# Two graph attention layers in one stage each, with a running softmax over chunks of 32 edge tiles

**Profile.** One profiled execution on the slowest core, in us unless ns is written; L12 is line 12 of the kernel. 1 busy time (PEld: TensorE's weight loads), 2 busy tenths in 40 slices (PEclk: granted clock), 3 DMA queues, 4 the chain that ended last, 5 costly groups with the idle time before them and its releaser, 6 DMA issues. The chain is left out here.

```text
span 8631.0 us, 98234 instructions
## 1 busy us (share of the span) xinstructions
PE 3824.8 (44%) x22250; PEld 3488.0 (40%) x22250; DVE 3289.7 (38%) x8047; ACT 2043.3 (24%) x3881; POOL 4689.7 (54%) x5007
## 2 busy tenths in 40 slices
PE   3333332463666666566433333433333544444356
PEld 2333332352556555566322323422322443343246
DVE  4223224776444444776322222322222311111475
ACT  1000000583333333897100000000000200000077
POOL 2666564350666666232466666466666266666344
PEclk8666666796666666877655555655555655555589
DMA  5555554341444444554111111111111233333244
GB/s 155 166 162 166 160 164 128 102 151 36 126 125 129 125 125 125 177 195 139 43 45 44 45 45 44 45 45 44 45 45 44 47 90 86 87 91 88 61 131 137
DMA packets 973175, 864.30 MB, mean 100 GB/s; under 512 B 350004, under 2 KB 837256, under 8 KB 972808
## 3 DMA queue, kind: packets, MB, share of 16 engines
q1 hardware_dynamic: 798344, 452.32, 18.3%
q0 software_dynamic: 159744, 356.39, 15.1%
q10 hardware_dynamic: 14976, 54.53, 1.8%
HBM read 669.20 MB, written 193.56 MB: 100 GB/s over the span
## 5 line engine op out<-in xcount | busy, mean ns | idle before, releaser
L773 POOL DMA_INDIRECT sum_rows<-tab_row,sum_idx x1664 | 1574.4, 946 | 631.4 <-issue 560.8
L392 PE MATMUL l_pK<-l_winr,l_hotT 128*128 128x128 f32 (+2 forms) x4992 | 999.7, 363 | 1784.4 <-ACT l_hotT L434 996.3
L910 DVE TENSOR_TENSOR acc<-acc,sum_pA 128x128 f32 x4160 | 990.8, 288 | 1937.7 <-DMA att<-in_L_gnn_a_r 896.9
L392 PEld LDWEIGHTS l_pK<-l_winr,l_hotT 128*128 128x128 f32 x4992 | 953.6, 294 | 1870.9 <-issue 1461.8
L807 PE MATMUL sum_pA<-sum_hot,sum_rows 128*128 128x128 f32 x3328 | 772.6, 426 | 1679.9 <-DMA sum_rows<-tab_row,sum_idx 1640.8
L807 PEld LDWEIGHTS sum_pA<-sum_hot,sum_rows 128*128 128x128 f32 x3328 | 719.6, 328 | 1732.9 <-issue 869.5
L374 POOL DMA_INDIRECT l_rows<-tab_ax,l_idx x832 | 816.1, 981 | 316.3 <-issue 257.9
L374 POOL DMA_INDIRECT l_rows<-tab_qv,l_idx x832 | 789.0, 948 | 316.2 <-issue 268.9
L374 POOL DMA_INDIRECT l_rows<-tab_wh,l_idx x832 | 787.4, 946 | 316.2 <-issue 283.4
L807 PE MATMUL sum_pA<-sum_hot,sum_wrow 128*128 128x128 f32 x4992 | 723.4, 305 | 358.3 <-DVE sum_hot L261 238.6
L807 PEld LDWEIGHTS sum_pA<-sum_hot,sum_wrow 128*128 128x128 f32 x4992 | 662.2, 214 | 408.4 <-issue 280.9
(11 more groups left out here) (235 smaller groups left out, 4597.5 us busy)
## 6 DMA issues: line engine op xcount, KB each, us to landing
spill<-l_rows SPq DMA_DIRECT2D x312, 512.0 KB
sum_rows<-spill SPq DMA_DIRECT2D x312, 512.0 KB
l_winr<-tab_k SPq DMA_DIRECT2D x840, 64.0 KB
sum_line<-src_lo ACTq DMA_DIRECT2D x104, 512.0 KB, 4.2
l_winr<-tab_b SPq DMA_DIRECT2D x840, 32.0 KB
sum_rows<-tab_row,sum_idx POOLq DMA_INDIRECT x1664
l_winr<-tab_er SPq DMA_DIRECT2D x840, 2.0 KB
l_rows<-tab_qv,l_idx POOLq DMA_INDIRECT x832
```

Of the source, the lines that this page charges most:

```text
L392: last = nc.tensor.matmul(pK[:, b, u, :], hotT[:, b, u, :], winr[:, b * TB + u, :], start=True, stop=True)
L773: nc.gpsimd.indirect_dma_start(rows[:, u, :], None, tab_row, bass.IndirectOffsetOnAxis(idx[:, u:u + 1], 0)).then_inc(s_rows[b], 16)
L910: nc.vector.tensor_tensor(acc[:, u % 2, bass.ds(at, P)], acc[:, u % 2, bass.ds(at, P)], pA[:, b, u, :], ALU.add).then_inc(s_add, 1)
```

**Old kernel.**

- time before, median of 3 runs: 8650.34 us (8635.33 to 8653.92)
- the profiled execution's own time, its span: 8632.76 us, 8631.0 us
- granted TensorE clock, mean: 0.645
- busy: PE, PEld, DVE: 44%, 40%, 38%
- busy: ACT, POOL: 24%, 54%

**Task.**

```python
# layer 0 (E edges, H = 4 heads of D = 32)
a = einsum('ehd,ehd->eh', q[src], k[dst]) / sqrt(D)
m = segment_max(a, dst); ex = exp(a - m[dst])
agg = segment_sum(v[src] * (ex / segment_sum(ex, dst)[dst])[:, :, None], dst)
# layer 3
e = leaky_relu(e_l[:, row] + e_r[:, col], 0.2) + log(clip(edge_weight, 1e-8))
alpha = exp(e.T - segment_max(e.T, col)[col])
alpha = alpha / (segment_sum(alpha, col)[col] + 1e-8)
out = segment_sum(alpha[:, :, None] * Wh[row], col) + bias
```

**Patch.**

`score_pass`, `softmax` and `aggregate` of layers 0 and 3 become one stage, `attend`. Its loop has no hardware loop any more: it is written out over 208 groups of 4 tiles. In step `s` the engines form the scores of group `s` and weigh and sum group `s - 10`. Between them lies the softmax of a chunk of 8 groups: the scores of 32 tiles are turned so that each partition holds the 128 edges of one tile and head, and scans, with 32 x 32 transposes on VectorE for the carry from tile to tile, find maxima and sums. The largest score and the sum of the last open destination are carried to the next chunk, and a factor corrects what that destination has in `acc` so far. The gathered rows stay in SBUF, in a ring of 12 groups, so the store to `spill` and its load fall away in these layers; the weighting moves from GpSimd to VectorE, and all one-hot matrices of the sums are made by ScalarE. The copy of the indices on GpSimd is gone. `acc` is one array where there were two halves, for the other layers too, and its matmuls in `node_phase` are half as many. `score_pass` for layer 1 becomes `edge_pass`, otherwise as it was.

```diff
-        acc = sb("acc", [P, 2, ROWS])
+        acc = sb("acc", [P, ROWS])
...
+        def attend(layer):
+            G = 4
+            NG = T // G
+            CG = CH // G
+            LAG = CG + 2
+            R = LAG + 2
+            WR = 3
+            LOAD = 8
...
+                rows = sb(L + "rows", [P, R, G, RW], fp32, cx)
+                winr = sb(L + "winr", [P, WR, G, WW], fp32, cx)
...
+                        for g in range(NG):     # sync
...
+                            if g >= WR:
+                                sp.wait_ge(s_dst, g - WR + 1)
+                            for u in range(G):
+                                sp.dma_start(winr[:, g % WR, u, :], win[bass.ds(at[g * G % LOAD + u], P), :]
+                                             ).then_inc(s_win[g % WR], 16)
...
+                        for g in range(NG):     # gpsimd
+                            if g >= R:
+                                pool.wait_ge(s_wrow, g - R + 1)
+                            for u in range(G):
+                                t = g * G + u
+                                nc.gpsimd.indirect_dma_start(
+                                    rows[:, g % R, u, :], None, table,
+                                    bass.IndirectOffsetOnAxis(src_idx[:, t:t + 1], 0)).then_inc(s_rows[g % R], 16)
...
+                        turn(0)                 # tensor
+                        for s in range(STEPS):
+                            c, j = s // CG - 1, s % CG
+                            if 0 <= c < CT and j == 0:
+                                turn_logits(c)
+                            if s < NG:
+                                spread(s)
+                            if s + 1 < NG:
+                                turn(s + 1)
+                            if s >= LAG:
+                                sum_up(s - LAG)
+                            if 0 <= c < CT and j == 1:
+                                turn_weights(c)
...
+                        for s in range(STEPS):  # scalar
+                            c, j = s // CG - 1, s % CG
+                            if s + 1 < NG:
+                                copy_turned(s + 1)
+                            if 0 <= c < CT and j == 0:
+                                act_e.wait_ge(s_diff, c + 1)
+                                nc.scalar.activation(ex[:], ex[:], ACT.Exp, scale=scale).then_inc(s_exp, 1)
+                            if LAG <= s + 1 < STEPS:
+                                hot_part(s + 1 - LAG)
...
+                        def meet(g):            # vector
...
+                            if layer == 0:
+                                nc.vector.tensor_tensor(prod[:, g % 2], mine[:, :, 0:F], pK[:, g % 2], ALU.mult
+                                                        ).then_inc(s_part, 1)
+                                dve.wait_ge(s_part, g + 1)
+                                nc.vector.tensor_reduce(to, prod[:, g % 2].rearrange("p t (h d) -> p t h d", d=D), AX, ALU.add
+                                                        ).then_inc(s_used, 1)
...
+                        def scan_forward(data, marks, links, dat, op0, op1, first):
+
+                            k.link(nc.vector.tensor_tensor_scan(fw[:], marks[:, 0:P], data, first, op0, op1))
+                            k.link(nc.vector.transpose(dat[:, 1:CH + 1], fw[:, P - CH:P]))
+                            k.link(nc.vector.tensor_tensor_scan(runF[:], links[:, 0, :], dat[:], first, op0, op1))
+                            k.link(nc.vector.transpose(start[:], runF[:, 0:CH]))
+                            k.link(nc.vector.tensor_tensor_scan(fw[:], marks[:, 0:P], data, start[:, CH - 1:CH], op0, op1))
...
+                        def weigh(g):
...
+                            nc.vector.tensor_tensor(wrow[:, g % 2].rearrange("p t (h d) -> p t h d", d=D),
+                                                    rows[:, g % R, :, v0:v0 + F].rearrange("p t (h d) -> p t h d", d=D),
+                                                    weights[:, t:t + G, :].unsqueeze(3).to_broadcast([P, G, H, D]),
+                                                    ALU.mult).then_inc(s_wrow, 1)
...
+                        for s in range(STEPS):
+                            c, j = s // CG - 1, s % CG
+                            if s + 1 < NG:
+                                onehot_for(s + 1)
...
+                            if 0 <= c < CT and j == 0:
+                                maxima(c)
+                            if 0 <= c < CT and j == 1:
+                                weights_of(c)
+                            if s < NG:
+                                meet(s)
+                            if j == CG - 3 and s < NG:
+                                mark_runs(s // CG)
+                            if LAG <= s + 1 < STEPS:
+                                weigh(s + 1 - LAG)
+                            if s >= LAG:
+                                add_windows(s - LAG)
...
-                                for k in range(2):
-                                    last = nc.tensor.matmul(pA[:, u, :], accs[:, k, u * P:(u + 1) * P], ident[:],
-                                                            start=k == 0, stop=k == 1 and own is None)
+                                last = nc.tensor.matmul(pA[:, u, :], accs[:, u * P:(u + 1) * P], ident[:],
+                                                        start=True, stop=own is None)
...
-        score_pass(0)
-        softmax(0)
-        aggregate("sum0", "head")
+        attend(0)
...
-        score_pass(3)
-        softmax(3)
-        aggregate("sum4", "head")
+        attend(3)
```

**Estimate beforehand.** The prediction took GpSimd's gathers to bound the attention layers, with softmax and sum hidden under them: 8650 - 1083 - 40 = 7527, set at 7560 us since lost overlap is likelier than hidden gain; range 7360 to 7960 us.

**Outcome.** The kernel now needs 4.0% less time.

| | before | after |
|---|---|---|
| time, median of 8 runs each | 8649.39 us (8635.33 to 8661.68) | 8300.69 us (8294.84 to 8317.48) |
| ratio after / before | | 0.9601, 95% interval 0.9591 to 0.9612 |
| span of the profiled execution | 8631.0 us | 8303.8 us |

What follows compares the result with a forecast made beforehand.

Steps and rivals of the forecast that it cites:

- the softmax and the sum run under the gathers: Layers 0 and 3: a layer becomes the longer of GpSimd and VectorE, 1300 and 1200 us; 3583 becomes 2500, 1083 less.
- held by the length and number of the gathers: Score stages of both attention layers before: 832 gathers need about 1105 us of the 1275 to 1325 us they span.
- VectorE there as nearly idle: Score stages before: VectorE has little work during the gathers, which span about 1275 to 1325 us.
- Direction: Whole kernel: faster 0.93, same 0.01, slower 0.06.
- 3583: Layers 0 and 3 before the change: 1839 and 1744 us, the start for the forecast saving of 1083 us.
- The 198 us that it took for the softmax: Attention layers before: softmax of 198 us standing behind the gathers, to be hidden under them.
- VectorE's work: Layer 0: 832 us for 208 groups at 4.0 us plus 286 us of softmax for 26 chunks, 1120 us.
- The strongest rival: Attention steps: handoffs do not overlap, a group takes 9 us instead of 6, about 8890 us; slower had 0.06.
- One accumulator for all layers: One accumulator instead of two saves clearing and matmuls, roughly 40 us.

**Why the forecast of 7560 us was too low.**

**Main cause.** The prediction let the softmax and the sum run under the gathers: a layer was to take the longer of GpSimd (1050 to 1150 us) and VectorE (1120 us), with waits 1300 and 1200 us. This is the step that failed: the layers took 1647 and 1549 us, 696 us more together, of the 741 us by which the forecast was too low. While GpSimd streams gathers, the signals (semaphores) by which TensorE tells VectorE and ScalarE that its matmuls are done come late, so what was put beside the gathers does not run freely beside them. With the same number of rows brought by plain transfers and no gathers the kernel took 7547.43 us instead of 8300.69, the layers 1199 and 1216 us, and no add or score operation waited for a late signal. With unread gathers added to that kernel it took 9576.97 us, and 14 of 208 groups got done in the 1133 us in which the gathers ran.

In the changed kernel itself this shows as VectorE standing ready for its adds, with the matmuls ended long before: 87 adds in both layers started over 1 us after both the matmuls and VectorE's own work, about 490 us in all. The profile puts such waits down to "remote", a signal whose sender had ended well before. They sum to 501 us ahead of VectorE's adds and 276 us ahead of its score operations, 777 us; the gathers cost these layers 781 us (3196 against 2415 without them), though not each of these waits need be on the path. ScalarE waits in the same way (327.6 us in layer 0), so the hold-up is not one between VectorE and GpSimd alone.

The sign stood in the kernel before. While it gathered for layer 0, VectorE waited 538.1 us for late signals of TensorE ahead of its score products, and ScalarE 778.6 us:

```profile
L433 ACT ACTIVATE l_hotT<-l_pT 128x512 f32<-128x512 f32 x105 | 62.7, 597 | 1236.6 <-remote 778.6 <-issue 265.2 <-PE l_pT L384 189.7
```

The prediction read these stages as held by the length and number of the gathers, and VectorE there as nearly idle. Since the stages of the kernel before are hardware loops, and the kernel without gathers is written out like the changed one, written-out code is not the reason for the late signals.

The Trainium skill, "SBUF — State Buffer", section "SBUF: two separate sides", says that a DMA cannot be slowed by an operation of an engine, nor the other way round; the trace agrees for the single operations (the product over 512 columns took 681 ns with gathers, 688 ns beside unread ones and 679 ns without any; a gather took 0.95 us at the median in every kernel that gathers), and the time was lost between operations.

**Direction.** Faster was right: the layers still went from 3555 to 3196 us by the stages of the two traces; in layer 0 a softmax of 126 us and a sum of 337 us no longer stand behind the gathers, and the one stage is 310 us longer than the score pass was. The prediction started from 3583, since it put the end of layer 0's sum at 1957 us where its last add ends at 1925.6: 28 us of its error. The 198 us that it took for the softmax held the end of the score pass as well.

**VectorE's work was priced well.** Four passes at 0.68 us, four adds and an 11 us softmax per chunk made 1120 us for layer 0; the trace shows 1019 us busy, with passes of 0.68 us and adds of 0.29 us. Without gathers layers 0 and 3 took 2415 us together, against 2500 forecast. The price of the steps held; the overlap with the gathers did not.

**The softmax is not hidden.** With the scans, transposes and reciprocals left out the kernel took 7983.6 us in one run, 317 us less, where VectorE had 464 us less work. The prediction had counted the softmax in VectorE's sum and was right in that; its words that it hides under the gathers hold for a part only.

**The strongest rival was not it.** That the handoffs within a step do not overlap, and a group takes 9 us, would have made 8890 us. Without gathers the same handoffs ran in 1199 us for 208 groups, 5.8 us each with the softmax; a strict order of steps is not what cost the time.

**One accumulator for all layers saves nothing that can be measured.** It was to save some 40 us. The node phases did get about 70 us shorter, but the edge-weighted sum of layer 1 went from 576 to 697 us, because adds into one array wait for each other where adds to two halves overlapped. With two halves put back that sum took 567 us and the node phases 68 us more, and the kernel 8296.89 us, against 8300.69: no difference outside the intervals. The prediction looked only at what the halves cost, not at what they allowed.

**What stays open.** By what path a gather holds back a signal of TensorE, whether by GpSimd's own work on it or by the packets of its queue, and why the hold-up falls on the adds of about one group in five. As the profile models the ends of matmuls, it does not tell either whether their last results or only their signals come late. Letting GpSimd start its gathers only after the adds behind the weighting that freed their buffers made the waits ahead of the adds shorter (5.0 us at most in layer 0 instead of 8.2) and more frequent (70 instead of 47), and left the time at 8289.80 us.

**What to carry to other kernels.**

Work put beside a dense stream of gathers from GpSimd is not free, even if no engine and no DMA share looks full: before such a fusion, look in the stages that already gather for waits that end with a signal whose sender ended long before (538.1 us ahead of the score products here), and let plain transfers bring what does not need an index. When two buffers become one, ask which dependent operations they kept apart, in every stage that shares them: here 70 us of gain in one place went in a loss of 121 us in another.

**What the hardware showed that was not expected.**

A stream of 828 gathers at one per 1.37 us, which nobody waited for, cut the work of the other engines to 105 us of VectorE's in 1133 us (907 in the 1095 us behind it), with operations of unchanged length. In the kernel after, a signal of matmuls that ended at 791.75 us let the add start at 798.67, 0.35 us after the last gather that GpSimd could start. There the late signals were those of TensorE to VectorE and ScalarE; TensorE's own turns and sums started within 0.1 us of the last result that they wait for. The length of such a wait follows what GpSimd may still start (with gathers that wait for the adds as well, at most 5.0 us in layer 0 instead of 8.2), but shortening each one did not shorten their sum (508 us of late adds in both layers, as against 490).
